# A wavelet and depthwise convolution on one core: weight tables for 16 channels written first, the other 80 in strips during the periods

## The chip, the cores and the metric

One core of a Trainium2 chip. The metric is the device time of one execution in microseconds (us). "Before" and "after" are medians over several executions.

## What is computed

x has 8 images, 96 channels and 224 x 224 pixels in fp32. Each channel is convolved on its own, with a 5 x 5 kernel and with a three-level Haar wavelet whose bands have 5 x 5 kernels of their own.

```python
g  = group_norm(x, 32 groups of 3 channels)          # no affine part
cur = g
for i in range(3):                                   # levels 0, 1, 2
    co  = haar2d(cur); cur = co[:, :, 0]             # ll, lh, hl, hh
    level[i] = dwconv5x5(co, wconv_w[i]) * wscale[i] # depthwise, 'SAME'
next_ll = 0
for i in reversed(range(3)):
    next_ll = ihaar2d(level[i] with ll += next_ll)
out = x + dwconv5x5(g, base_w) * base_scale + base_b + next_ll
```

## The kernel before

**Tiling.** Each image plane is cut into 14 row blocks of 16 rows; 14 x 8 images are 112 partitions, and one channel is a tile X[112, 3584]. X has six slots, so channel ch uses slot ch % 6. The convolution, with the Haar transform and its inverse folded in, becomes matmuls against banded weight tiles: TW0 (level 0 and base), TW1 and TW2 (levels 1 and 2), each doubled for two channels. Each fp32 operand is split into an fp16 high part and a low part, so a product is three matmuls.

**Weight tables.** The weight tiles of a channel are cut by DMA from three tables in HBM, table[0..2], one row a channel. At the start DVE computes a small padded patch ZP for all 96 channels, which lie on 96 partitions, and then the patch is copied 32 times into an SBUF image of each table ("spread", spread_places, L182): 32 entries at shifted places, each 96 x 480 fp16. Level 1's and level 0's images are spread by DVE (L574 to L576) into EB, which lies in X slots 3 to 5, and EA, which lies in XHL, the tile of the normalised, transposed input; level 2's by ACT (L364) into EC, a place of its own. A level-0 row is 15,360 fp16, the others are 18,528.

**The head on SP.** After the loads of channels 0 to 2 SP stores the first 16 rows of each table (L258), waits for the three, issues channel 0's weight loads (L262 to L264, 8 DMAs), then stores the other 80 rows of each (L266), waits for level 1's (L268) and loads channels 3 to 5 into slots 3 to 5 (L271, 12 DMAs). POOL waits for both level-0 stores (L329, L330) and then clears XHL's outer columns (L334); ACT waits for that before its first copy into XHL (L420).

**A period.** One period handles one channel on PE: level-0 and base products in five blocks (outer, inner, own), haar_1 and haar_2 make levels 1 and 2, the seven groups of transposes prepare the next channel, and level_2, own_1 and (in the next period) outer_1 are the deeper levels. ACT (L431 to L450) writes high halves (high_t, L373; high_1, L379; high_2, L384), normalises the next channel (L397), and takes the level-2 and level-1 results out of PSUM (n2_out, L404; n1_out, L410). In every third period it takes a root (L415). DVE writes low halves (low_t L549, low_1 L556, low_2 L562), adds each block's result to X (final, L572) and takes the statistics of channel ch + 4 (chan_stats, L508, eight pieces a channel); those of channels 3 and 4 come at the end of period 0 (L635). POOL adds the coarse levels to X (L316, L325).

**Order.** Every engine runs its list in the order written, with semaphores by hand. SP in period ch interleaves the weight loads of ch + 1, the stores of ch - 1 and the loads of ch + 5 (L274 to L291). PE's period begins by waiting for its weights (tw_in, L807).

Of the kernel before, what the change touches and what calls it, by code (L numbers as in the profile page):

```python
# [11 lines left out]
def build(nc, x, base_w, base_b, base_scale, wconv_w, wscale, ident_c, avg_c, haar0_c, haar1_c, out):  # L12
# [24 lines left out]
    FIRST = 16  # L37
# [11 lines left out]
    with ctx:  # L49
# [71 lines left out]
        table_in = [sem(f"table_in{lv}") for lv in range(LV)]  # L121
# [60 lines left out]
        def spread_places(lv):  # L182

            for q in range(4):
                rp, cp = q // 2, q % 2
                for c2 in range(8):
                    c = 2 * c2 + cp
                    entry = 16 * rp + c if lv == 0 else 16 * (c // 8) + 8 * rp + c % 8
                    src = ZP[:, lv, PATCH * q:PATCH * q + PATCH, :, 14 - 2 * c2:38 - 2 * c2]
                    place = entry * ENTRY[lv] + (EDGE if lv else 0)  # L190
                    yield PLACE[lv][:, place:place + PX].rearrange("p (n a b) -> p n a b", a=2, b=24), src

        @block.sync
        def _(sp):
# [60 lines left out]

            for lv in (1, 0, 2):
                sp.wait_ge(spread[lv], 1)
                sp.dma_start(table[lv].ap()[0:FIRST, :], PLACE[lv][0:FIRST, :]).then_inc(table_first[lv], 16)  # L258
# [6 lines left out]
            for lv in range(LV):  # L265
                sp.dma_start(table[lv].ap()[FIRST:C, :], PLACE[lv][FIRST:C, :]).then_inc(table_in[lv], 16)  # L266

            sp.wait_ge(table_in[1], 16)  # L268
# [3 lines left out]


            for ch in range(C):  # L274
                if ch + 1 == FIRST:
                    for lv in range(LV):
                        sp.wait_ge(table_in[lv], 16)
                more = not past_end(ch + 1)
                store = ch > 0
                load = store and not past_end(ch + 5)  # L280
                out_place = x_place(ch - 1) if store else 0
                in_place = x_place(ch + 5) if load else 0
                for q in range(PARTS + 1):

                    for turn, load_level in enumerate((load_tw0, load_tw2, load_tw1)):
                        if more and q == turn:
                            load_level(ch + 1)
                    if store and q < PARTS:
                        store_part(ch - 1, q, out_place)
                    if load and q > 0:  # L290
                        load_part(ch + 5, q - 1, in_place)  # L291

# [18 lines left out]
        def _(pool):  # L311
# [18 lines left out]
            pool.wait_ge(table_in[0], 16)  # L330
# [13 lines left out]
        def _(act):  # L344
# [19 lines left out]
            for dst, src in spread_places(2):  # L364
                op = nc.scalar.activation(dst, src, ACT.Copy)  # L365
# [50 lines left out]

            root(0)
# [13 lines left out]
            for ch in range(C):  # L431
# [8 lines left out]
                if more:  # L440
                    normalise(ch + 1, 1)
                    normalise(ch + 1, 2)
                    for g in range(4):
                        high_t(ch + 1, g)
                n2_out(ch)
                if more:
                    for g in (4, 5, 6):
                        high_t(ch + 1, g)
                if ch % GC == 1 and not past_end(ch + 2):
# [5 lines left out]
        def _(dve):  # L455
# [43 lines left out]
            def spread_table(lv):  # L499
                for dst, src in spread_places(lv):  # L500
# [72 lines left out]

            dve.wait_ge(edges_clear, 2)  # L574
            spread_table(1)
            spread_table(0)  # L576
# [11 lines left out]
            for ch in range(C):  # L588
                more = not past_end(ch + 1)
                stats = ch > 0 and not past_end(ch + 4)  # L590
                fresh = ch % GC == 1 and not past_end(ch + 2)
                if stats:
                    chan_stats(ch + 4, 0, 4)
                for h in range(2):
# [12 lines left out]
                if stats:  # L607
                    last = chan_stats(ch + 4, 7, 8)
                if more:
                    for g in (2, 3):  # L610
                        low_t(ch + 1, g).then_inc(t_low, 1)
                if fresh:
# [22 lines left out]
                if ch == 0:  # L635

                    chan_stats(3, 0, 8)
                    chan_stats(4, 0, 8)
# [275 lines left out]
```

## Time and profile before

| | us |
|---|---|
| median of 3 runs | 1908.8 |
| lowest, highest | 1908.79, 1924.05 |
| the profiled execution | 1929.6 |
| its span, first to last instruction | 1926.8 |
| its mean granted TensorE clock | 0.988 of full speed |

Times in the rows are us from the span's start. PE is TensorE's matmuls and PEld its weight loads, which overlap; DVE is VectorE, ACT ScalarE, POOL GpSimd, SPq the DMA issues of SyncE. Brackets at the end of a row hold the engine's idle time before it and what ended that. A matmul's end is modelled; "issue" is a wait for which the profile shows no releaser. DMA moved 364.77 MB at a mean of 189 GB/s.

### The profile page before, as it was taken

To read this page: it belongs to the slowest core of one execution; us is meant where nothing else is said; L and a number is where in the kernel's file an instruction comes from. 1 tells how busy PE (TensorE), PEld (TensorE's weight loads), DVE (VectorE), ACT (ScalarE), POOL (GpSimd) and SP (SyncE) were. 2 spreads that over 40 slices of the span, in tenths; PEclk is the share of its full clock that TensorE was granted. 3 is DMA by queue.
4 is the path that set the end of the run, shared out by engine and by line. 5 is a ranking of instruction groups with operands and counts; after the bars stand their busy time and mean duration, and the time that the engine had idled before them with its cause. 6 is when DMAs were issued, how large, how long until landed. Compare 5 with 4: busy or idle time off the path is not lost.

```text
span 1926.8 us, 92681 instructions
## 1 busy us (share of the span) xinstructions
PE 1790.6 (93%) x41696; PEld 1665.3 (86%) x41696; DVE 1485.9 (77%) x2790; ACT 983.0 (51%) x1520; POOL 962.4 (50%) x966
## 2 busy tenths in 40 slices
PE   0589999999999999999999999999999999999997
PEld 0478889889999998989998989989989898999996
DVE  7387778778888887878787878787868787878864
ACT  6345455545555554545454545455545554555552
POOL 0045454545455554545464545464646464646554
PEclk9999999999999999999999999999999999999998
DMA  7856667666767777676766776767767766677743
GB/s 160 267 144 181 196 189 202 179 200 187 206 192 201 196 197 202 183 208 174 201 187 180 198 201 185 208 180 197 194 187 192 201 190 182 189 203 197 199 128 110
DMA packets 148216, 364.77 MB, mean 189 GB/s; under 512 B 24656, under 2 KB 61520, under 8 KB 147536
## 3 DMA queue, kind: packets, MB, share of 16 engines
q1 hardware_dynamic: 147824, 358.86, 66.8%
q8 instruction: 330, 5.41, 1.2%
q14 instruction: 62, 0.51, 0.1%
HBM read 194.56 MB, written 164.20 MB: 186 GB/s over the span
## 4 chain that ended last, share of the span: by engine, by line
POOL 37%; issue 36%; PE 22%; DMA 2%; ACT 1%; DVE 1%; SPq 0%; DVEq 0%; POOLq 0%
POOL X L325 30%; PE O L683 13%; POOL N L316 8%; PE A L683 4%; PE S L676 3%; PE S L696 1%; ACT EC L365 1%; DMA table<-EC 1%; DMA table<-XHL 1%; PE S L708 0%; DMA TW<-table 0%; DMA out<-X 0%; DVE X L650 0%; POOL XHL L334 0%; SPq L228 0%
## 5 line engine op out<-in xcount | busy, mean ns | idle before, releaser
L683 PE MATMUL O<-TW,XHL 128*128 128x192 f16 (+3 forms) x24192 | 1155.7, 217 | 23.4 <-issue 12.8
L683 PEld LDWEIGHTS O<-TW,XHL 64*128 64x128 f16 (+1 forms) x24192 | 1016.3, 96 | 101.2 <-issue 62.3
L325 POOL TENSOR_TENSOR X<-X,N 112x448 f32<-112x448 f32 x762 | 764.2, 1042 | 7.5
L316 POOL TENSOR_TENSOR N<-N 112x448 f32<-112x448 f32 x192 | 194.6, 1035 | 888.9 <-ACT N L410 888.9
L549 DVE TENSOR_TENSOR XHL<-S,XHL 128x448 f16<-128x448 f32 x672 | 395.1, 619 | 277.1 <-ACT XHL L373 276.7
L373 ACT ACTIVATE XHL<-S 128x448 f16<-128x448 f32 x672 | 334.9, 542 | 421.0 <-PE S L676 314.0
L572 DVE SCALAR_TENSOR_TENSOR X<-O,X 112x896 f32<-112x896 f32 (+2 forms) x480 | 481.9, 1004 | 76.8 <-PE O L683 72.6
L508 DVE BATCH_NORM_STATS2 ST<-X 112x6 f32<-112x448 f32 x768 | 440.5, 615 | 20.9 <-DMA X<-in_x 19.0
L683 PE MATMUL A<-TW,XH 64*128 64x80 f16 (+5 forms) x8256 | 403.5, 199 | 21.6 <-issue 21.6
L397 ACT ACTIVATE XN<-X,NB,RG 112x1024 f32<-112x1024 f32 (+1 forms) x288 | 387.0, 1376 | 1.3 <-DVE SQ L544 1.3
L683 PE MATMUL A<-TW,XL 64*128 64x96 f16 (+6 forms) x4128 | 371.2, 199 | 8.0 <-issue 7.8
L676 PE MATMUL S<-ident,XN 112*128 112x112 f32 x2688 | 339.7, 265 | 30.9 <-ACT XN L397 26.1
L683 PEld LDWEIGHTS A<-TW,XH 64*128 64x128 f16 (+1 forms) x8256 | 341.1, 96 | 21.0 <-issue 20.8
L676 PEld LDWEIGHTS S<-ident,XN 112*128 112x128 f32 x2688 | 273.3, 143 | 35.1 <-ACT XN L397 26.9
L683 PEld LDWEIGHTS A<-TW,XL 64*128 64x128 f16 (+1 forms) x4128 | 246.0, 96 | 12.0 <-issue 11.8
L410 ACT ACTIVATE N<-A 112x896 f32<-112x896 f32 x96 | 88.1, 917 | 132.3 <-PE A L683 132.3
L404 ACT ACTIVATE N<-A,bias 112x224 f32<-112x224 f32 x96 | 43.0, 448 | 180.6 <-PE A L683 180.6
L556 DVE TENSOR_TENSOR XL<-S,XH 128x448 f16<-128x448 f32 x192 | 99.0, 558 | 22.7 <-ACT XH L379 22.4
L384 ACT ACTIVATE XH<-S 128x224 f16<-128x224 f32 x96 | 34.3, 358 | 156.9 <-PE S L708 156.9
L379 ACT ACTIVATE XH<-S 128x448 f16<-128x448 f32 x192 | 85.1, 494 | 6.8 <-PE S L696 6.5
L696 PE MATMUL S<-XHL,haar 128*32 128x448 f16 (+1 forms) x1536 | 82.9, 335 | 1.7 <-issue 1.6
L696 PEld LDWEIGHTS S<-XHL,haar 128*32 128x32 f16 x1536 | 32.2, 96 | 26.5 <-issue 3.9
(57 smaller groups left out, 297.0 us busy)
## 6 DMA issues: line engine op xcount, KB each, us to landing
X<-in_x SPq DMA_DIRECT2D x384, 392.0 KB
out<-X SPq DMA_DIRECT2D x384, 392.0 KB
TW<-table SPq DMA_DIRECT2D x384, 72.0 KB, 3.9
TW<-table SPq DMA_DIRECT2D x384, 30.0 KB, 3.5
table<-X SPq DMA_DIRECT2D x1, 2895.0 KB, 24.1
table<-EC SPq DMA_DIRECT2D x1, 2895.0 KB, 35.0
table<-XHL SPq DMA_DIRECT2D x1, 2400.0 KB, 14.3
table<-X SPq DMA_DIRECT2D x1, 579.0 KB, 15.0
```

The source lines that it names most:

```text
L316: op = nc.gpsimd.tensor_tensor(v, v, n, ALU.add)
L325: op = nc.gpsimd.tensor_tensor(v, v, n, ALU.add)
L373: nc.scalar.activation(XH[:, ch % 2, 4 * g:4 * g + 4, SHIFT:SHIFT + P], src, ACT.Copy).then_inc(t_high, 1)
L397: nc.scalar.activation(dst, src, ACT.Identity, scale=RG[0:P, 0:1], bias=NB[0:P, 0:1]).then_inc(norm_done, 1)
L410: nc.scalar.activation(N1[0:P, :].rearrange("p (b n) -> p b n", b=2), A2[0:P, :, 0:4 * HC], ACT.Copy, scale=0.5 / (S_X * S_W)).then_inc(n1 ...
L508: op = nc.vector.bn_stats(ST[0:P, 8 * (ch % GC) + c, :], X[0:P, ch % SLOTS, c * PIECE:(c + 1) * PIECE])
L549: return nc.vector.tensor_tensor(XL[:, ch % 2, 4 * g:4 * g + 4, SHIFT:SHIFT + P], src, XH[:, ch % 2, 4 * g:4 * g + 4, SHIFT:SHIFT + P], AL ...
L556: nc.vector.tensor_tensor(XL1[:, 4 * h:4 * h + n, SHIFT:SHIFT + P], src, XH1[:, 4 * h:4 * h + n, SHIFT:SHIFT + P], ALU.subtract).then_inc( ...
L572: nc.vector.scalar_tensor_tensor(t, o, 1.0 / (S_X * S_W), t, ALU.mult, ALU.add).then_inc(fin, 1)
L676: op = nc.tensor.transpose(bank[:, n * P:(n + 1) * P], XN[0:P, at_n:at_n + 128], ident[:, :])
L683: op = nc.tensor.matmul(bank, lhs, rhs, start=not begun[0], stop=True, skip_group_check=True)
L696: op = nc.tensor.matmul(dst, haar0[:, :], src, start=part == 0, stop=part == 1, skip_group_check=True)
```

## The change

Only the first 16 rows of each table are stored in the head, each row in four pieces, in the order of levels 0, 1, 2. The stores of the other 80 rows, and the waits of SP and POOL for them, are gone from there. Those rows leave in strips of eight entries (four strips a level), all of them out of EC: level 2's strips, spread in the head as before, after the last loads of periods 1 to 4, level 1's in periods 4 to 7 and level 0's in 8 to 11. For levels 1 and 0 ACT spreads the patch anew into EC, one strip of eight copies a period in periods 3 to 10: three copies ahead of n2_out, three ahead of the seventh high_t and two behind it. The loads of channels 3 to 5 follow channel 0's weight loads at once. DVE spreads level 0 first, and takes the statistics of channel 3 at the start of period 0 and those of channel 4 around its third and fourth low_t.

```diff
--- before.py
+++ after.py
@@ -34,7 +34,9 @@
     EPS = 1e-5
     PX = PATCH * 2 * 24
     EDGE = 2 * 48
-    FIRST = 16
+    FIRST, PIECES = 16, 4
+    STRIP = 8
+    STRIPS = 32 // STRIP
     PXE = PX + EDGE
 
     BLOCKS = [(0, 3), (3, 6), (6, 9), (9, 12), (12, NJ)]
@@ -118,7 +120,8 @@
         patch_done = sem("patch_done")
         spread = [sem(f"spread{lv}") for lv in range(LV)]
         table_first = [sem(f"table_first{lv}") for lv in range(LV)]
-        table_in = [sem(f"table_in{lv}") for lv in range(LV)]
+        strip_ready = sem("strip_ready")
+        strip_out = [sem(f"strip_out{k}") for k in range(STRIPS)]
         haar_done = sem("haar_done")
         x_in = [[sem(f"x_in{s}{q}") for q in range(PARTS)] for s in range(SLOTS)]
         stored = [sem(f"stored{q}") for q in range(PARTS)]
@@ -179,16 +182,32 @@
         def s_bank(g):
             return S[S_OF[f"t{g}"]]
 
-        def spread_places(lv):
-
-            for q in range(4):
-                rp, cp = q // 2, q % 2
-                for c2 in range(8):
-                    c = 2 * c2 + cp
-                    entry = 16 * rp + c if lv == 0 else 16 * (c // 8) + 8 * rp + c % 8
-                    src = ZP[:, lv, PATCH * q:PATCH * q + PATCH, :, 14 - 2 * c2:38 - 2 * c2]
-                    place = entry * ENTRY[lv] + (EDGE if lv else 0)
-                    yield PLACE[lv][:, place:place + PX].rearrange("p (n a b) -> p n a b", a=2, b=24), src
+        def spread_places(lv, tile, entries=range(32)):
+
+            for entry in entries:
+                rp, c = (entry // 16, entry % 16) if lv == 0 else (entry // 8 % 2, 8 * (entry // 16) + entry % 8)
+                c2, q = c // 2, 2 * rp + c % 2
+                src = ZP[:, lv, PATCH * q:PATCH * q + PATCH, :, 14 - 2 * c2:38 - 2 * c2]
+                place = entry * ENTRY[lv] + (EDGE if lv else 0)
+                yield tile[:, place:place + PX].rearrange("p (n a b) -> p n a b", a=2, b=24), src
+
+
+
+        def strip_leaving(ch):
+            if 1 <= ch <= STRIPS:
+                yield 2, ch - 1
+            if STRIPS <= ch < 2 * STRIPS:
+                yield 1, ch - STRIPS
+            if 2 * STRIPS <= ch < 3 * STRIPS:
+                yield 0, ch - 2 * STRIPS
+
+        def strip_spread(ch):
+
+            n = ch - STRIPS + 1
+            return (1 - n // STRIPS, n % STRIPS) if 0 <= n < 2 * STRIPS else None
+
+        def strip_entries(k):
+            return range(STRIP * k, STRIP * k + STRIP)
 
         @block.sync
         def _(sp):
@@ -252,29 +271,35 @@
                 for q in range(PARTS):
                     load_part(ch, q, x_place(ch))
 
-
-            for lv in (1, 0, 2):
+            for lv in range(LV):
                 sp.wait_ge(spread[lv], 1)
-                sp.dma_start(table[lv].ap()[0:FIRST, :], PLACE[lv][0:FIRST, :]).then_inc(table_first[lv], 16)
+                n = TABLE[lv] // PIECES
+                sp.dma_start(table[lv].ap()[0:FIRST, :].rearrange("c (k n) -> c k n", n=n),
+                             PLACE[lv][0:FIRST, 0:TABLE[lv]].rearrange("c (k n) -> c k n", n=n)).then_inc(table_first[lv], 16)
             sp.wait_ge(pads_clear, 4)
             for lv in range(LV):
                 sp.wait_ge(table_first[lv], 16)
             load_tw0(0)
             load_tw1(0)
             load_tw2(0)
-            for lv in range(LV):
-                sp.dma_start(table[lv].ap()[FIRST:C, :], PLACE[lv][FIRST:C, :]).then_inc(table_in[lv], 16)
-
-            sp.wait_ge(table_in[1], 16)
+
             for ch in range(GC, SLOTS):
                 for q in range(PARTS):
                     load_part(ch, q, x_place(ch))
 
+            def store_strip(lv, k):
+                if lv < 2:
+                    sp.wait_ge(strip_ready, (1 - lv) * STRIPS + k + 1)
+                n0, n1 = STRIP * k * ENTRY[lv], STRIP * (k + 1) * ENTRY[lv]
+                if lv > 0 and k == STRIPS - 1:
+                    n1 += EDGE
+                sp.dma_start(table[lv].ap()[FIRST:C, n0:n1], EC[FIRST:C, n0:n1]).then_inc(strip_out[k], 16)
+
 
             for ch in range(C):
                 if ch + 1 == FIRST:
-                    for lv in range(LV):
-                        sp.wait_ge(table_in[lv], 16)
+                    for k in range(STRIPS):
+                        sp.wait_ge(strip_out[k], LV * 16)
                 more = not past_end(ch + 1)
                 store = ch > 0
                 load = store and not past_end(ch + 5)
@@ -289,6 +314,8 @@
                         store_part(ch - 1, q, out_place)
                     if load and q > 0:
                         load_part(ch + 5, q - 1, in_place)
+                for lv, k in strip_leaving(ch):
+                    store_strip(lv, k)
 
             for q in (1, 0, 2, 3):
                 store_part(C - 1, q, x_place(C - 1))
@@ -327,7 +354,6 @@
 
 
             pool.wait_ge(table_first[0], 16)
-            pool.wait_ge(table_in[0], 16)
             for b in range(2):
                 for t in (XH, XL):
                     for m0, m1 in ((0, SHIFT), (SHIFT + P, MCOL)):
@@ -361,7 +387,7 @@
 
             act.wait_ge(patch_done, 1)
             act.wait_ge(edges_clear, 4)
-            for dst, src in spread_places(2):
+            for dst, src in spread_places(2, EC):
                 op = nc.scalar.activation(dst, src, ACT.Copy)
             op.then_inc(spread[2], 1)
             for t in (XH1, XL1, XH2, XL2):
@@ -413,6 +439,14 @@
             def root(group):
                 wait(act, var_ready, group + 1)
                 nc.scalar.activation(SQ[0:P, 1:2], SQ[0:P, 0:1], ACT.Sqrt).then_inc(root_done, 1)
+
+            def spread_strip(lv, k, n0, n1):
+
+                for gone in range(k + 1) if lv == 0 else (k,):
+                    act.wait_ge(strip_out[gone], (2 - lv) * 16)
+                for dst, src in spread_places(lv, EC, strip_entries(k)[n0:n1]):
+                    op = nc.scalar.activation(dst, src, ACT.Copy)
+                return op
 
             root(0)
             normalise(0, 0)
@@ -442,10 +476,19 @@
                     normalise(ch + 1, 2)
                     for g in range(4):
                         high_t(ch + 1, g)
+                strip = strip_spread(ch)
+                if strip is not None:
+                    spread_strip(*strip, 0, 3)
                 n2_out(ch)
                 if more:
-                    for g in (4, 5, 6):
+                    for g in (4, 5):
                         high_t(ch + 1, g)
+                if strip is not None:
+                    spread_strip(*strip, 3, 6)
+                if more:
+                    high_t(ch + 1, 6)
+                if strip is not None:
+                    spread_strip(*strip, 6, STRIP).then_inc(strip_ready, 1)
                 if ch % GC == 1 and not past_end(ch + 2):
                     root(group_of(ch) + 1)
 
@@ -497,7 +540,7 @@
             dve.wait_ge(patch_done, 1)
 
             def spread_table(lv):
-                for dst, src in spread_places(lv):
+                for dst, src in spread_places(lv, PLACE[lv]):
                     op = nc.vector.tensor_copy(dst, src)
                 op.then_inc(spread[lv], 1)
 
@@ -571,9 +614,9 @@
                 o = O2[pair(ch, v)][0:P, :, 0:8 * (e1 - e0)].rearrange("p b (r w) -> p b r w", r=8)
                 nc.vector.scalar_tensor_tensor(t, o, 1.0 / (S_X * S_W), t, ALU.mult, ALU.add).then_inc(fin, 1)
 
+            spread_table(0)
             dve.wait_ge(edges_clear, 2)
             spread_table(1)
-            spread_table(0)
             for ch in range(GC):
                 op = chan_stats(ch, 0, 8)
             stats_mean(op, 0)
@@ -587,10 +630,13 @@
 
             for ch in range(C):
                 more = not past_end(ch + 1)
+
                 stats = ch > 0 and not past_end(ch + 4)
                 fresh = ch % GC == 1 and not past_end(ch + 2)
                 if stats:
                     chan_stats(ch + 4, 0, 4)
+                if ch == 0:
+                    chan_stats(3, 0, 8)
                 for h in range(2):
                     low_1(ch, h)
                 final(ch, 0)
@@ -606,9 +652,13 @@
                         low_t(ch + 1, g).then_inc(t_low, 1)
                 if stats:
                     last = chan_stats(ch + 4, 7, 8)
+                if ch == 0:
+                    chan_stats(4, 0, 4)
                 if more:
                     for g in (2, 3):
                         low_t(ch + 1, g).then_inc(t_low, 1)
+                if ch == 0:
+                    chan_stats(4, 4, 8)
                 if fresh:
                     stats_mean(last, group_of(ch) + 1)
                 final(ch, 3)
@@ -632,10 +682,6 @@
                     op.then_inc(t_low, 1)
                     if fresh:
                         stats_scale(ch + 2, group_of(ch) + 1)
-                if ch == 0:
-
-                    chan_stats(3, 0, 8)
-                    chan_stats(4, 0, 8)
 
 
             wait(dve, n1_evac, at(1, C - 1, 1))
```

## Rows read from the trace of the kernel before

**Rows 1.** The page's part 1: busy us, share of span, instructions of each engine.
```profile
PE 1790.6 (93%) x41696; PEld 1665.3 (86%) x41696; DVE 1485.9 (77%) x2790; ACT 983.0 (51%) x1520; POOL 962.4 (50%) x966
```
**Rows 2.** Waits of PE, whole span: total us, times, longest.
```profile
PE A L683 <- issue: 29.4, 23, 3.7
PE S L676 <- ACT XN L397: 26.1, 3, 20.9
...
PE O L683 <- DMA TW<-table: 8.8, 4, 7.6
```
**Rows 3.** Timeline 39 to 66: start us, us, engine, line, operation, idle before.
```profile
42.20 1.70 SPq L222 DMA_DIRECT2D TW<-table  x4
...
42.23 1.75 PE L676 MATMUL S<-ident,XN 112*128 112x112 f32 x8 [3.04 <-ACT XN L397]
...
46.52 0.58 SPq L266 DMA_DIRECT2D table<-XHL  x1
...
60.90 3.37 POOL L334 MEMSET XHL<- 128x224 f16 x8 [60.46 <-DMA table<-XHL]
62.70 0.98 ACT L373 ACTIVATE XHL<-S 128x448 f16<-128x448 f32 x2 [20.52 <-POOL XHL L334]
```
**Rows 4.** Timeline 66 to 150, rows of period 0 and the gap behind it.
```profile
71.21 15.46 SPq L205 DMA_DIRECT2D X<-in_x  x12
...
73.56 0.87 PE L683 MATMUL O<-TW,XHL 64*128 64x80 f16 x18 [1.39 <-DVE XHL L549]
...
76.99 1.04 DVE L556 TENSOR_TENSOR XL<-S,XH 128x448 f16<-128x448 f32 x2 [3.58 <-ACT XH L379]
...
85.54 1.15 DVE L549 TENSOR_TENSOR XHL<-S,XHL 128x448 f16<-128x448 f32 x2
...
88.82 1.09 DVE L572 SCALAR_TENSOR_TENSOR X<-O,X 112x896 f32<-112x896 f32 x1
...
89.69 2.49 SPq L228 DMA_DIRECT2D TW<-table  x4
...
93.58 0.39 PEld L676 LDWEIGHTS S<-ident,XN 112*128 112x128 f32 x4
...
95.34 10.62 DVE L508 BATCH_NORM_STATS2 ST<-X 112x6 f32<-112x448 f32 x20
...
102.56 0.86 PE L683 MATMUL O<-TW,XHL 64*128 64x80 f16 x18 [7.65 <-DMA TW<-table]
```
**Rows 5.** Windows: busy us of each engine, granted clock, DMA share, GB/s.
```profile
82.70:98.00 15.30, 11.20 (x233) 10.68 (x227) 10.30 (x17) 5.59 (x10) 0.00 (x0) 1.00 0.87 259
98.00:102.50 4.50, 0.00 (x0) 0.00 (x0) 4.50 (x10) 0.00 (x0) 0.00 (x0) 0.68 0.12 39
...
182.70:190.50 7.80, 7.80 (x217) 6.84 (x216) 7.32 (x21) 5.00 (x8) 5.29 (x6) 1.00 0.31 72
```
**Rows 6.** Timeline of ACT: the N copies and the gaps in a period.
```profile
105.06 0.92 ACT L410 ACTIVATE N<-A 112x896 f32<-112x896 f32 x1 [10.29 <-PE A L683]
...
125.13 0.92 ACT L410 ACTIVATE N<-A 112x896 f32<-112x896 f32 x1 [1.44 <-PE A L683]
...
143.36 0.92 ACT L410 ACTIVATE N<-A 112x896 f32<-112x896 f32 x1 [1.51 <-PE A L683]
...
184.13 0.92 ACT L410 ACTIVATE N<-A 112x896 f32<-112x896 f32 x1 [0.57 <-PE A L683]
...
197.15 0.45 ACT L404 ACTIVATE N<-A,bias 112x224 f32<-112x224 f32 x1 [1.68 <-PE A L683]
...
200.36 0.54 ACT L373 ACTIVATE XHL<-S 128x448 f16<-128x448 f32 x1 [1.70 <-PE S L676]
```
**Rows 7.** Timeline of PE: the first matmuls of a later period.
```profile
182.70 0.54 PE L683 MATMUL O<-TW,XHL 64*128 64x80 f16 x18
```
**Rows 8.** Timeline 0 to 90: ACT spreads the level-2 table.
```profile
11.32 15.89 ACT L365 ACTIVATE EC<-ZP 96x480 f16<-96x480 f16 x32
```
**Rows 9.** One line's instructions: durations (min, median, max), first and last start.
```profile
L404 ACT ACTIVATE N<-A,bias x96: 447/448/451, 91.0 to 1909.9; 112x224 f32<-112x224 f32 x96
```

## Prediction

> **What bounds the kernel now.** I read the page's busy shares first, then PE's waits, then the start in order of time. PE is busy 93% of the span and DVE 77%, ACT 51% [rows 1]: a period (one channel) is PE's, and the rest is cover. Its waits say where PE is not the bound. Two of them lie in the head alone: 26.1 us for the normalised input in front of transposes (3 times, the longest 20.9) and 8.8 us for weight tiles (longest 7.6); a third, "issue", is spread over the whole run, 29.4 us in 23 places before one group [rows 2]. So what the change is worth is read from the first 103 us, and what it costs from the periods that follow.
>
> The first hold: ACT has channel 0's first quarter normalised and PE has transposed it by 43.98, but ACT can't write the high halves into XHL, since the level-0 table of all 96 channels still lies there. SP issues the store of channels 16 to 95 only at 46.52, after the eight weight loads that begin at 42.20. POOL waits for it until 60.90, clears the columns, and ACT goes on at 62.70 after 20.52 idle [rows 3]. The second hold: the level-1 table lies in X's slots 3 to 5, so the twelve loads of channels 3 to 5 are issued from 71.21; channel 1's eight weight loads stand behind them on SP's queue, the last issued by 92.18, land when PE resumes at 102.56, and PE has been idle 7.65 us [rows 4]. PE's granted clock falls in that idle stretch (mean 0.68, from 2.4 to 1.2 GHz) [rows 5].
>
> **The change, part by part.** *Columns.* POOL now waits only for the level-0 store of 16 channels. That one is on record: the weight loads at 42.20 wait for all three small stores, so it has landed by then, and its 3.37 us of clearing need not be through before the first transposes. I expect the store, now first of three, well before. Then the two high copies run when PE delivers: four of the eight transposes that start at 42.23 and take 1.75 are ready near 43.1, the last at 43.98, so the second copy (half of 0.98, plus about 0.1 of handover) ends at 44.6 instead of 63.68 [rows 3]. Gain 19.0. Everything up to period 0 follows at the same distances: it starts at 73.56 - 19.0 = 54.5 [rows 4]. Channel 0's weight loads are issued until 46.5 as before, so 8 us of cover are left for them to land in.
>
> *Twelve loads and the second wait.* They follow the weight loads at 46.5 and no large store competes. Period 0 ran from 73.56 to the matmul idle that began at 94.91, 21.35 long; after, it ends near 75.9. Channel 1's weights: the loads took 15.46 to issue (until 86.67) and the eight weight loads 5.5 more (until 92.18), so the last is issued at 46.5 + 20.9 = 67.4 or sooner. By data: twelve loads of 112 x 896 fp32 are 4.8 MB, with 0.4 of weights 5.2 MB, at the 259 GB/s of 82.7 to 98 some 20 us, thus through by 66.7 [rows 4, 5]. Both are ahead of 75.9, so the 7.65 goes.
>
> *The clock.* With it goes the slow restart. The N copy of channel 0 begins 105.06 - 102.56 = 2.50 after the period's first matmul; at full clock it is 184.13 - 182.70 = 1.43. The next pitch is 20.07 and the one after 18.23 [rows 4, 6, 7]. That makes 1.07 + 1.84 = 2.9. The Trainium skill (TensorE: Matmul & The Clock Gate, section "What's actually happening") says that the default state is half rate and that activity releases it. By that rule period 0, which again follows idle time, keeps its slow opening; the trace agrees in that it is 21.35 long against a pitch of 18.23.
>
> *Statistics of channels 3 and 4.* 20 pieces took 10.62 in the idle gap, 0.53 each [rows 4]. Sixteen move into period 0, where DVE is the nearest rival of PE. Channel 3's eight (4.3) start as the period does and stand in front of the level-1 low halves, which came 3.4 into it (76.99, behind 3.58 idle): these are 0.8 late, within the slack that DVE's idle shows. Channel 4's first four (2.1) start after the low halves that end at 86.69. In the old trace's times: they end at 88.8, the next two low halves (1.15) at 90.0, the second four at 92.1, the fourth output addition (1.09, at 88.82 before) at 93.2 and the low half behind it, on which the seventh group of transposes waits, with its handover at about 93.95. The transposes began near 93.6 [rows 4]: 0.35 late. Cost 0.35; bounds 0 and, with no cover at all, 16 x 0.53 = 8.5. The last four of the 20 are channel 5's and take the place that other periods give them.
>
> *Copies on ACT.* One copy is 15.89 / 32 = 0.497 [rows 8]. Eight of them in periods 3 to 10, 64 in all, 31.8 us. They stand as 3, 3 and 2 before instructions ahead of which ACT is idle for 1.68, 1.70 and 1.44 [rows 6]; they need 1.49, 1.49 and 0.99. In a period with a root the last gap is 0.57 (at 184.13): root and N copy may then be 0.4 late, and the N copy's user on PE, the level-2 products, comes half a period later. Behind the first three n2_out waits, and behind it PE's level-1 products; a handover of 0.1 or 0.2 too much disappears in the fifth block's matmuls. The semaphore waits are for strips sent two periods earlier. Cost 0; bounds 0 and 31.8.
>
> *Strips on SP.* Twelve stores of 80 rows, 0.61 or 0.74 MB, 8.4 MB in all, come behind a period's last load and ahead of the next channel's weight loads. What is behind them are weights wanted a period later, and then an output store that waits for POOL anyway. DMA is at 0.31 and 72 GB/s in that part of a period (182.7 to 190.5) [rows 5]: the data goes there. The direct price is 0. But they add 17 to 20% to the 3.6 MB of a period (four loads and four stores of 0.40, weights 0.4). The L404 starts, 91.0 and 1909.9, are 95 pitches apart; 1818.9 less 95 x 18.23 less the 10.6 of gap and clock is 76.5, thus 0.8 a period [rows 9], and PE's "issue" waits make up much of it. If it grows with the traffic: 0.8 x 0.2 x 11 periods = 1.8. I take 1.8; bounds 0 and one longest issue wait of 3.7 for each strip, 44.4 [rows 2].
>
> The Trainium skill (Runtime: NRT & Kernel Launch, section "Instruction fetch mechanics") says that an engine's instructions come by its own DMA queue in 16 KiB blocks, and calls that hidden. If those waits are fetches, the 29.4 us of rows 2 speak against "hidden"; by the rule the strips would cost nothing and the sum would be 1.8 less.
>
> **Sum.** -19.0 - 7.65 - 2.9 + 0.35 + 1.8 = -27.4 against the profiled execution (span 1926.8, 1929.6 with what surrounds it): span about 1899.4. The median of the runs shown is 1908.8, some 21 below that execution; the head is the same there, so 1908.8 - 27.4 = 1881.4.
>
> **Rivals.** *The weight wait moves and stays.* From the last weight issue to PE's resumption 10.4 us passed before (92.18 to 102.56). If that lag holds, 67.4 + 10.4 = 77.8: PE idles 1.9 and the clock may cost up to 2.9 again: 1883 to 1886. Against it, the lag was backlog of a table store still draining. Chance 0.12.
> *The small stores, now in four pieces a row, or channel 0's weights come late.* With over 5 us of cover little reaches PE; if 5 do, 1886. Chance 0.05.
> *The steady part stalls differently.* The runs before reach from 1908.79 to 1924.05; every later instruction is shifted against the transfers, and a rise of 15.3 gives 1896.7. Chance 0.15; a luckier one, 9 lower, 0.06.
> *Copies on ACT are not hidden.* All 31.8 on the path give 1913.2. It speaks against this that each group is shorter than its gap. The gain is spent from 0.43 of each copy on. Chance 0.04.
> *The other side: each strip holds up PE's instructions.* Twelve waits of 3.7 us give 1879.6 + 44.4 = 1924.0, slower; from 2.4 a strip on the gain is gone, from 4.0 it is slower by over 1%. For it: PE does wait for "issue" in a full queue; against it, the quiet slice. Chance 0.03.
> My forecast, all of the head and small change behind it, 1876 to 1886, has 0.55.
>
> **How the numbers follow.** Low end: 1881.4 less the 1.8, less the 3.1 by which period 0 exceeds a pitch, less some luck: 1872. High end: the first three rivals, 1896. This leaves about 2 in 10 out. One per cent, 19 us, is about what this measurement can tell from no change; 1889.7 is its border. Faster by more than that has 0.84, within 0.13, slower 0.03.
>
> **What would show it.** ACT's first two high copies at 43 to 45 and not 62.7; POOL's clearing before 42; period 0's first matmul at 54 to 55; no DMA wait above 1 us at period 1's first matmul and clock 1.0 there; the channel-0 N copy near 77. In periods 3 to 10, pitches of L404 near 18.2 with copies in the gaps. It is wrong if PE waits for n2_evac or the seventh transposes in those periods, if the first weight tiles become the last thing period 0 waits for, or if "issue" waits bunch in the first eleven periods.

## The result and the profile after

| | before | after |
|---|---|---|
| median of 20 runs each, us | 1914.9 | 1903.7 |
| lowest, highest | 1903.8, 1932.9 | 1892.4, 1913.3 |
| ratio after / before, 95% interval | | 0.9949 (0.9924 to 0.9974) |
| profiled execution: span | 1926.8 | 1894.5 |

The change makes the kernel faster, but by 11 us at the median (0.5% by the ratio), not by 27: the time lies above the range of 1872 to 1896. (The median of before is 6 us above that of the three runs which the forecast started from; the forecast's step of 27.4 would have led to 1887.5.) The two profiled executions are 32 us apart, since that of before lies 15 us above its median and that of after 7 us below; so only stretches of the two traces are compared here, not their spans.

The head in the profile after, in order of time (start, us, engine, line, operation, idle before it):

```profile
33.25 3.36 POOL L360 MEMSET XHL<- 128x224 f16 x8 [32.81 <-DMA table<-XHL]
...
43.34 1.21 ACT L399 ACTIVATE XHL<-S 128x448 f16<-128x448 f32 x2 [1.18 <-PE S L722]
...
47.34 10.26 SPq L224 DMA_DIRECT2D X<-in_x  x12
...
54.43 0.86 PE L729 MATMUL O<-TW,XHL 64*128 64x80 f16 x18 [1.39 <-DVE XHL L592]
...
59.72 2.49 SPq L247 DMA_DIRECT2D TW<-table  x4
...
72.13 0.26 PE L729 MATMUL O<-TW,XHL 64*128 64x80 f16 x5 [2.19 <-issue]
...
78.13 0.54 PE L729 MATMUL O<-TW,XHL 64*128 64x80 f16 x18
```

Both holds are gone. POOL clears the columns from 33.25 and ACT's first two high copies start at 43.34, where they stood at 62.70 [rows 3]. Period 0 starts at 54.43 against 73.56, and period 1 at 78.13 with no idle before it, against 102.56 behind 7.65 idle [rows 4].

What the head is worth, and what the periods cost, is read from one instruction that every period has, ACT's copy of N (n1_out). It runs 1.43 us into PE's next period: that of channel 0 at the start of period 1 marks the end of the head, that of channel 12 at the start of period 13 the end of the strips. In the trace after:

```profile
79.56 0.92 ACT L436 ACTIVATE N<-A 112x896 f32<-112x896 f32 x1 [1.51 <-PE A L729]
...
320.42 0.92 ACT L436 ACTIVATE N<-A 112x896 f32<-112x896 f32 x1 [2.55 <-PE A L729]
```

and in a second trace of the kernel before (on another chip; in the first they start at 105.06 [rows 6] and 335.69):

```profile
105.56 0.92 ACT L410 ACTIVATE N<-A 112x896 f32<-112x896 f32 x1 [10.37 <-PE A L683]
...
331.60 0.92 ACT L410 ACTIVATE N<-A 112x896 f32<-112x896 f32 x1 [2.30 <-PE A L683]
```

Twelve periods took 230.6 and 226.0 us before, 228.3 in the mean. They took 240.9 after, and 242.1 and 248.2 in two more traces of the changed kernel, 243.7 in the mean. So 25.7 us are gained ahead of the first mark (105.3 less 79.6) and 15.4 are given back behind it. The 10.3 left agree with the 11 us of the medians.

Where PE spent the time shows in windows over the last eleven of these periods (busy us of PE, PEld, DVE, ACT, POOL, granted clock, DMA share, GB/s), first the two traces of the kernel before,

```profile
125.10:335.70 210.60, 204.24 (x4787) 190.13 (x4781) 166.38 (x300) 109.02 (x169) 110.59 (x110) 0.99 0.68 191
124.80:331.60 206.80, 202.89 (x4787) 188.57 (x4781) 167.41 (x305) 109.14 (x169) 110.59 (x110) 1.00 0.70 196
```

then the second and third of the changed kernel (its first is shown below, in the experiment without the strip stores):

```profile
98.40:321.90 223.50, 208.14 (x4781) 190.95 (x4777) 166.93 (x304) 140.78 (x232) 110.48 (x110) 0.98 0.74 217
98.30:327.60 229.30, 209.44 (x4787) 192.93 (x4783) 167.25 (x303) 140.44 (x233) 110.38 (x110) 0.98 0.74 213
```

In the mean PE is idle for 16.6 us where it was for 5.1, and busy for 208.4 where it was for 203.6, with the same matmuls at a lower mean clock. Of the idle time, waits for weights make 6.4, 7.9 (7.1 of it up to 320) and 4.7 us in the three traces (none before), waits without a releaser ("issue") 7.8, 5.8 and 14.6 (6.2 and 3.8 before), and waits for DVE 1.4 at most. The growth is thus 6.3 us of weight waits, some 4.8 of slower clock and some 4.4 of "issue" waits, the last no larger than what differs between traces of one kernel.

PE's waits from 75 to 320 in the trace after (total, times, longest), with DVE's wait for X among them:

```profile
DVE ST L551 <- DMA X<-in_x: 11.2, 10, 2.8
...
PE O L729 <- DMA TW<-table: 6.4, 4, 3.7
...
PE A L729 <- issue: 4.3, 3, 2.0
PE O L729 <- issue: 3.3, 4, 1.1
```

After the head the kernel before had no wait of PE for weights from 103 to 345 us. This one has four, in periods with strips. The longest lies behind the one period in which two strips leave, here SP's queue from 155.9:

```profile
155.93 4.17 SPq L224 DMA_DIRECT2D X<-in_x  x2
160.14 1.00 SPq L296 DMA_DIRECT2D table<-EC  x2
161.19 7.58 SPq L241 DMA_DIRECT2D TW<-table  x4
168.81 0.88 SPq L233 DMA_DIRECT2D out<-X  x1
169.73 1.80 SPq L247 DMA_DIRECT2D TW<-table  x2
171.57 0.85 SPq L233 DMA_DIRECT2D out<-X  x1
172.89 0.86 SPq L224 DMA_DIRECT2D X<-in_x  x1
173.80 1.20 SPq L247 DMA_DIRECT2D TW<-table  x2
```

and what PE and DVE do then, by the timelines of the two engines:

```profile
178.16 1.15 DVE L551 BATCH_NORM_STATS2 ST<-X 112x6 f32<-112x448 f32 x2 [2.85 <-DMA X<-in_x]
...
178.51 0.83 PE L729 MATMUL O<-TW,XHL 64*128 64x80 f16 x18 [3.71 <-DMA TW<-table]
```

Four weight loads take SP 7.58 us to issue where they took about 2 before. Everything behind them in SP's list comes later for it, and the last two weight loads of channel 6 are issued until 175.00, when its period is due at 174.8 (the texts on record below call them channel 5's). PE waits 3.71 us and restarts at the lower clock: busy us of the engines, granted clock, DMA share and GB/s from 174 to 182,

```profile
174.00:178.00 4.00, 0.80 (x19) 0.66 (x17) 0.62 (x1) 1.52 (x3) 0.00 (x0) 1.00 0.85 241
178.00:182.00 4.00, 3.49 (x86) 3.14 (x90) 1.91 (x4) 0.92 (x1) 0.03 (x1) 0.57 0.82 268
```

and this period is 24.6 us long (156.38 to 180.98 by the N copies).

### The profile page after: what moved, and what is told of

It is laid out like the page before. It is cut to its first block, busy times and chain, and to the rows that moved or that the text cites. A ratio compares the mean times of both kernels' runs of the same rounds, so it can differ in the third digit from the quotient of the medians.

```text
span 1894.5 us, 92764 instructions
## 1 busy us (share of the span) xinstructions
PE 1786.4 (94%) x41696; PEld 1659.9 (88%) x41696; DVE 1485.2 (78%) x2790; ACT 1013.6 (54%) x1584; POOL 961.1 (51%) x966
## 4 chain that ended last, share of the span: by engine, by line
POOL 38%; issue 37%; PE 22%; DMA 1%; DVE 1%; SPq 0%; DVEq 0%; POOLq 0%; ACT 0%
POOL X L352 30%; PE O L729 13%; POOL N L343 8%; PE A L729 4%; PE S L722 3%; PE S L742 1%; DMA table<-XHL 1%; PE S L754 0%; DVE XHL L544 0%; DMA TW<-table 0%; DMA out<-X 0%; DVE X L696 0%; POOL XHL L360 0%; DMA XN<-in_base_scale 0%; DVE XN L522 0%
## 5 line engine op out<-in xcount | busy, mean ns | idle before, releaser
L729 PE MATMUL O<-TW,XHL 128*128 128x192 f16 (+3 forms) x24192 | 1155.3, 217 | 24.6 <-issue 16.2
L722 PE MATMUL S<-ident,XN 112*128 112x112 f32 x2688 | 339.7, 265 | 12.6 <-ACT XN L423 7.0
L729 PEld LDWEIGHTS A<-TW,XH 64*128 64x128 f16 (+1 forms) x8256 | 338.8, 96 | 11.2 <-issue 10.9
L722 PEld LDWEIGHTS S<-ident,XN 112*128 112x128 f32 x2688 | 272.6, 143 | 18.9 <-ACT XN L423 7.8
## 6 DMA issues: line engine op xcount, KB each, us to landing
table<-X SPq DMA_DIRECT2D x1, 579.0 KB, 14.6
```

The source lines that it names most:

```text
L722: op = nc.tensor.transpose(bank[:, n * P:(n + 1) * P], XN[0:P, at_n:at_n + 128], ident[:, :])
L729: op = nc.tensor.matmul(bank, lhs, rhs, start=not begun[0], stop=True, skip_group_check=True)
```

## The experiments

Three sets, each on one chip with its own runs of the kernel before. "Twelve periods" is the time from the N copy of channel 0 to that of channel 12 in the one trace of the kernel; "median" is against the median of before on that chip (1927.8, 1912.8 and 1928.1).

The kernel before, run again beside itself, came out 5.1 us apart in the median, so medians that lie no further apart aren't told from each other.

| run | N copy of channel 0 | twelve periods | PE's waits for weights, 75 to 320 | median - before | ratio (95%) |
|---|---|---|---|---|---|
| before, again | 105.56 | 226.0 | 0 behind the head | +5.1 | 1.0014 (0.9979 to 1.0048) |
| changed, second trace | 79.85 | 242.1 | 7.1 | -8.9 | 0.9965 (0.9935 to 0.9995) |
| changed, third trace | 79.44 | 248.2 | 4.7 | -16.3 | 0.9894 (0.9843 to 0.9945) |
| no strip stores | 79.06 | 228.4 | 0 | -22.3 | 0.9884 (0.9830 to 0.9937) |
| no copies on ACT | 79.76 | 241.2 | 9.9 | -14.2 | 0.9919 (0.9884 to 0.9954) |
| neither: the head only | 82.62 | 227.1 | 0 | -23.5 | 0.9847 (0.9800 to 0.9894) |
| strips issued by ACT | 82.26 | 240.3 | 0 | -19.7 | 0.9898 (0.9848 to 0.9947) |
| the same, again | 81.63 | 231.3 | 0.6 | -15.2 | 0.9899 (0.9865 to 0.9933) |
| strips behind the weight loads | 79.33 | 246.4 | 0 | -1.7 | 0.9998 (0.9966 to 1.0030) |
| one strip a period | 81.66 | 241.0 | 2.7 | -15.5 | 0.9924 (0.9896 to 0.9952) |
| small strips, from SP | 81.70 | 230.6 | 0.4 | -18.9 | 0.9896 (0.9856 to 0.9936) |
| small strips, from ACT | 80.61 | 230.5 | 0 | -32.0 | 0.9821 (0.9790 to 0.9853) |

**Without the strip stores.** The loop over strip_leaving and the waits for strip_out are out, and the weights of a later channel are read from an earlier row:

```diff
-                for lv, k in strip_leaving(ch):
-                    store_strip(lv, k)
...
-                for gone in range(k + 1) if lv == 0 else (k,):
-                    act.wait_ge(strip_out[gone], (2 - lv) * 16)
...
-                    src = bass.AP(table[0], ch * TABLE[0], [[PX, 32], [1, PX]])
+                    src = bass.AP(table[0], (ch % FIRST) * TABLE[0], [[PX, 32], [1, PX]])
```

> Part left out: the twelve strip stores are not made, so channels 16 to 95 take the weight rows of channels 0 to 15 (the same loads, other rows); ACT's 64 copies stay. Theory A (the strips' data in SP's DMA queue holds up the weight and X loads behind it, and PE waits for weights): the 3.71 us wait for weights near 178 and the other two are gone, the N copy of channel 12 starts near 310 instead of 320, and the median is 8 to 12 us below the changed kernel. Theory B (ACT's copies hold PE up): no change, within 2 us of the changed kernel. Theory C (the loss is PE's own issue waits, that come by chance): the N copy of channel 12 within 3 us of 320.

```profile
79.06 0.92 ACT L431 ACTIVATE N<-A 112x896 f32<-112x896 f32 x1 [1.51 <-PE A L722]
...
307.44 0.92 ACT L431 ACTIVATE N<-A 112x896 f32<-112x896 f32 x1 [1.51 <-PE A L722]
```

Twelve periods are back at 228.4, the mean of the kernel before, with all 64 copies in place, and no wait for weights is left. (Channels 0 to 15 read their own rows here too, so up to the mark nothing else differs.) The windows over eleven of them, first this run,

```profile
97.60:307.40 209.80, 204.37 (x4781) 190.02 (x4777) 167.06 (x304) 139.94 (x232) 110.55 (x110) 0.99 0.69 193
```

then the changed kernel:

```profile
98.10:320.40 222.30, 207.68 (x4783) 191.51 (x4777) 167.47 (x304) 140.11 (x232) 110.42 (x110) 0.98 0.75 219
```

The same work takes 12.5 us longer with the strips' bytes under way: PE is idle for 14.6 us and not 5.4, and busy for 3.3 us more. SP's queue in the same period, whose N copy starts at 156.34 here and at 156.38 in the changed kernel:

```profile
151.24 2.97 SPq L224 DMA_DIRECT2D X<-in_x  x2
154.25 1.93 SPq L241 DMA_DIRECT2D TW<-table  x4
161.50 0.88 SPq L233 DMA_DIRECT2D out<-X  x1
162.42 1.83 SPq L247 DMA_DIRECT2D TW<-table  x2
164.30 0.85 SPq L233 DMA_DIRECT2D out<-X  x1
165.89 0.87 SPq L224 DMA_DIRECT2D X<-in_x  x1
166.80 1.19 SPq L247 DMA_DIRECT2D TW<-table  x2
```

The last weight load is issued by 167.99, 7.0 us earlier than with two strips, and the period that needs it starts near 173.5 (N copy at 174.96, less 1.43). That is the whole slack: 5.5 us from the issue to the use, in which the load has still to land. The 7.0 us aren't all made by the two strips of this period. SP's X loads come 4.7 us later already (155.93 against 151.24), part of it since PE's period was 2.1 us longer in the run without the stores (22.26 against 20.18), the rest with the strips before. So SP has nothing left of the idle 5.3 us (156.18 to 161.50) in which the run without them waits for POOL.

**Without the copies on ACT.**

```diff
-                strip = strip_spread(ch)
+                strip = None
...
-                if lv < 2:
-                    sp.wait_ge(strip_ready, (1 - lv) * STRIPS + k + 1)
```

> Part left out: ACT's 64 copies in periods 3 to 10, so that the strips of levels 1 and 0 hold level 2's numbers; the twelve strip stores stay where they are. Theory A (strips in the queue): as slow as the changed kernel, within 3 us, with the weight waits at channels 5 and later still there. Theory B (copies hold PE up): 8 to 12 us faster than the changed kernel.

```profile
79.76 0.92 ACT L434 ACTIVATE N<-A 112x896 f32<-112x896 f32 x1 [1.51 <-PE A L727]
...
320.95 0.92 ACT L434 ACTIVATE N<-A 112x896 f32<-112x896 f32 x1 [1.59 <-PE A L727]
```

241.2, as in the changed kernel, and more waits for weights, not fewer (9.9 us). The copies cost nothing that shows; all of the charge goes with the stores.

**The head only.** Both edits above together.

> Part left out: strip stores and ACT's copies both, channels 16 to 95 take the weight rows of channels 0 to 15. What is left is the head alone. Theory A: equal to the run without strip stores within 2 us, 22 to 27 us faster than the kernel before, ratio near 0.987. If the head were worth less than its 25.5 us in the median: 10 to 15 us faster than before, and the strips are not the cause.

227.1 for twelve periods and 23.5 us below the kernel before: the head's gain, read from one trace as 25.7, does reach the end of the kernel. Its N copy of channel 0 starts 3 us later than that of the changed kernel, though the head is the same and period 0 starts at 54.42: PE's "issue" wait in period 0, 2.19 us in the trace after, is 5.16 here.

**Strips issued by ACT.** The store moves from the end of SP's period to the end of ACT's, so that it goes through another DMA queue:

```diff
-                sp.dma_start(table[lv].ap()[FIRST:C, n0:n1], EC[FIRST:C, n0:n1]).then_inc(strip_out[k], 16)
+                act.dma_start(table[lv].ap()[FIRST:C, n0:n1], EC[FIRST:C, n0:n1]).then_inc(strip_out[k], 16)
```

> The twelve strip stores are issued by ACT, each at the end of the same period, in place of SP; nothing is left out. Theory A in its narrow form (first in, first out on SP's queue): the weight loads no longer stand behind a strip, the four level-0 weight loads of channel 5 issue in about 2 us instead of 7.6, no weight wait above 1 us, 6 to 10 us faster than the changed kernel. Theory A in its wide form (the bytes themselves are too many for the DMA engines in those periods): SP's issue is still slow and the gain under 3 us.

> The strips of full size issued by ACT again, now beside the changed kernel. Narrow form of theory A (what costs is that weight loads stand behind a strip in one queue): 6 to 10 us faster than the changed kernel. Wide form (0.6 to 0.74 MB more in one period delay X loads and fetches too, from whatever queue): 0 to 4 us faster.

The weight waits go (0 and 0.6 us in all). The time doesn't follow. In the third set, where the changed kernel ran beside it, the medians are 1913.0 and 1911.8; its twelve periods took 240.3 once, in an execution 17 us above its own median, and 231.3 once, in one at its median. The two measures disagree, and how much the other queue gains stays open. In the first trace PE waits for "issue" 10.7 us in all and DVE 12.8 for X; in the second it is 2.6 and 12.6. Nor does SP's issue come free: its four weight loads still take up to 6.6 us in the first trace and 3.5 in the second, though no strip stands in SP's list. The weights' place behind a strip is thus one way in which the strips cost, not the only one. The Trainium skill (Trainium Kernel Development and Optimization, section "Key Constraints") says that DMAs of all queues run on the same 16 engines, so that another issuing engine saves issue time alone; the two equal medians agree with it.

**Strips behind the weight loads.** On SP, in the same period, but after the last weight load:

```diff
                             load_level(ch + 1)
+                            if q == 2:
+                                for lv, k in strip_leaving(ch):
+                                    store_strip(lv, k)
```

> Each strip is issued by SP in the same period, but behind the last weight load of the next channel and ahead of the third output store, not ahead of the weight loads. Theory A narrow (the weights' place in the queue is what costs): PE's weight waits fall under 1.5 us in all, median 4 to 8 us below the changed kernel. Theory A wide (the bytes as such): the weight waits go, but waits for X loads and issue waits take their place, gain under 3 us.

PE's and DVE's waits from 75 to 320:

```profile
DVE ST L552 <- DMA X<-in_x: 27.1, 21, 5.4
...
PE S L755 <- DVE XL L600: 9.3, 6, 4.1
```

No wait for weights is left, and the kernel is as slow as before the change. Now SP's later X loads stand behind the strip. DVE waits for them at the start of a period with its statistics, and behind the statistics in its list are the level-1 low halves, on which haar_2 (L755) waits. The trade was foreseen as a possible one; that it would be worse than the place ahead of the weights was not.

**One strip a period.** Levels 1 and 0 leave and are spread a period later, so that period 4 sends one strip:

```diff
-            if STRIPS <= ch < 2 * STRIPS:
-                yield 1, ch - STRIPS
+            if STRIPS < ch <= 2 * STRIPS:
+                yield 1, ch - STRIPS - 1
...
-            n = ch - STRIPS + 1
+            n = ch - STRIPS
```

> Levels 1 and 0 leave and are spread one period later, so that no period sends two strips (periods 4 and 8 did not both do so: 4 did); all else as changed. Theory A: the wait of 3.7 us for channel 5's weights goes and with it the slow clock behind it, about 4 to 6 us of the loss; the smaller waits near channels 11 and 12 stay. Against it, if copies or fetches by chance made that period long: no difference.

The 3.7 us wait is gone, smaller ones stay (2.7 in all), and the median is 6.6 us below that of the changed kernel, though the two intervals overlap. The twelve periods of its trace are no shorter; that execution took 1907.3, 10 above its own median, so the trace settles nothing here.

**Small strips.** On top of the last edit, strips of 4 entries and 64 rows, 0.25 or 0.29 MB for 0.61 or 0.74, in periods 1 to 24 (the text on record says 23), from a head that stores 32 rows:

```diff
-    FIRST, PIECES = 16, 4
-    STRIP = 8
+    FIRST, PIECES = 32, 4
+    STRIP = 4
...
-                    spread_strip(*strip, 0, 3)
+                    spread_strip(*strip, 0, 2)
```

> 32 rows of each table are stored in the head instead of 16, and strips have 4 entries and 64 rows (0.25 to 0.30 MB instead of 0.61 to 0.74), in periods 1 to 23; ACT copies four a period. Theory A: a strip of 0.3 MB delays the weight loads by about 1 us, within their slack, so no weight waits in periods 1 to 23 and 8 to 12 us below the changed kernel, as with the head alone; the head may start up to 2 us later since its small stores have twice the bytes. Theory B (each additional strip or copy has a fixed price): worse than the changed kernel.

230.6 for twelve periods, 0.4 us of waits for weights, DVE's waits for X back at 3.5, and four weight loads are issued in 2 us in most periods. The median is 18.9 us below the kernel before and 9.9 below the changed kernel on the same chip. The head doesn't pay for its larger stores: period 0 starts at 54.41, and the N copy comes at 81.70 because the "issue" wait in period 0 is 3.79.

> Small strips (4 entries, 64 rows, one a period in periods 1 to 24, 32 rows stored in the head) issued by ACT. Wide form of theory A: the size is what counts, so it is within 3 us of the same strips issued by SP, 16 to 22 us faster than before. If the queue counted as well, another 3 us or more on top; if a DMA issue on ACT held its copies up, slower than from SP.

The same from ACT's queue, in the third set: 32.0 us below before and 15.8 below the changed kernel, the fastest version tried. The twelve periods are as long as from SP:

```profile
80.61 0.92 ACT L426 ACTIVATE N<-A 112x896 f32<-112x896 f32 x1 [1.51 <-PE A L729]
...
311.06 0.92 ACT L426 ACTIVATE N<-A 112x896 f32<-112x896 f32 x1 [1.02 <-PE A L729]
```

Only eleven of the 24 small strips have left by the mark of channel 12. By the N copy of channel 25 all have, and from that of channel 0 to it these two runs take 478.4 and 483.6 us, against 478.3 and 471.4 in the kernel before, 484.3 and 473.6 in the two runs without strip stores, and 488.4, 492.9 and 496.1 in the changed kernel. So a charge of the small strips isn't told from none by these traces, and that of the large ones is still there.

Whether the queue adds something for small strips isn't settled, as the two ran on different chips, and the changed kernel's own gain was 8.9 on the one and 16.3 on the other. These versions change three things at once (bytes a period, rows in strips, no doubled period); which of them does most was not taken apart.

**The two kernels again,** beside the others:

> The changed kernel itself, unaltered, so that it stands beside the others on one chip. All theories: 10 to 15 us below the kernel before, and weight waits of PE of 3 to 8 us in all in the first 320 us.

> The changed kernel, unaltered, beside the next two. All theories: N copy of channel 12 between 317 and 323, weight waits of PE of 6 to 8 us in the first 320 us, 7 to 13 us faster than before.

> The kernel before, unaltered, for a second trace of it beside the others. Theory A with the head's gain as read from the first traces: its N copy of channel 0 starts near 105 and that of channel 12 between 331 and 338, so that the 12 periods cost it at most 6 us beyond 18.23 each; if it came out near 342, part of what the strips are charged with would be chance.

The changed kernel's third trace took 248.2 for twelve periods, later than any theory said (channel 12's N copy at 327.6); the kernel before came out at 331.6, on the low side of what was written, so that the strips' charge of 15.4 isn't made by one unlucky trace of before.

## Why the prediction was wrong

*The columns.* Right. ACT's first two high copies end near 44.55 (44.6 forecast) and period 0 starts at 54.43 (54.5): -19.1.

*The second wait.* Right. The last of channel 1's weight loads is issued by 62.21, not 67.4, as the twelve loads took 10.26 to issue instead of 15.46. PE doesn't wait: -7.65.

*The clock.* The direction was right. The N copy of channel 0 starts 1.43 behind the period's first matmul, as forecast, and the next pitch is 18.52 after, against 20.07 and 19.26 in the two traces before: 0.7 to 1.6 us, not 1.84.

*The statistics in period 0.* Sized at +0.35. Period 0 is 23.70 long instead of 21.35, so 2.35 longer, 1.2 of it because the "issue" wait in it was 2.19 instead of 1.01:

```profile
90.49 0.27 PE L683 MATMUL O<-TW,XHL 64*128 64x80 f16 x5 [1.01 <-issue]
```

Behind that wait the granted clock is 0.72 in the mean (72.1 to 78.1), where it was 1.00 before, and over the whole period PE is busy 21.3 us for the same 391 matmuls, where it was 20.1; that is the rest. No PE wait for the seventh group of transposes shows, so the statistics themselves cost nothing that shows. The sum had no term for this wait. It stands ahead of the same five matmuls in every trace: 1.01 and 1.28 in the two of the kernel before, 1.63 to 5.16 in the twelve with the new head. The wait and the clock behind it are most of why the N copy of channel 0 came at 79.6, not at the 77.7 that follow from the forecast (105.06 - 19.0 - 7.65 - 1.07 + 0.35).

*The copies on ACT.* Right: no cost shows in the runs without them (241.2 with the stores, 227.1 without). The first three of period 4 and the n2_out behind them in the trace after:

```profile
148.00 1.58 ACT L448 ACTIVATE EC<-ZP 96x480 f16<-96x480 f16 x3
149.80 0.45 ACT L430 ACTIVATE N<-A,bias 112x224 f32<-112x224 f32 x1 [0.22 <-PE A L729]
```

n2_out still waits for PE, 0.22 us where it waited 1.68 [rows 6].

*The strips on SP: the step that failed.* It gave the stores a direct price of 0, because "what is behind them are weights wanted a period later, and then an output store that waits for POOL anyway", and 1.8 us for fetches. The runs show 15.4 us: 243.7 against 228.3 for twelve periods, and 228.4 as soon as the stores alone are gone. Three things were wrong in that sentence. The weights are wanted one period later if one looks at the first four; SP's list interleaves the last ones with the output stores, so that they are issued only 5.5 us ahead of their use. The price of a strip is not its own issue of 0.54 us but that of the loads behind it, 3.3 to 7.6 us for four loads that took 2 in most periods. And the X loads of that list, on which DVE's statistics open the next period, had little slack either: DVE already waited for X in the trace before, and these waits went from 4.1 and 3.1 us in its two traces (100 to 345) to 11.2, 21.5 and 14.3 (75 to 320). In the changed kernel DVE's lateness reaches PE with 1.4 us at most; it is in the run with the strips behind the weight loads that it costs, 10.4 us. The sum also had no term for the clock behind a wait, which the head's own second wait had priced at 2.9: PE is busy 4.8 us longer. The windows of the trace before told of a quiet slice of 7.8 us with a share of 0.31 [rows 5]; the strips fill it (182.0 to 188.5 in the trace after: 0.82 and 245 GB/s), and what used to follow comes later.

*The 1.8 us for fetches.* No run shows that the strips lengthen the "issue" waits. In the twelve periods they are 7.8, 5.8 and 14.9 us in the changed kernel and 6.9 and 3.8 in the kernel before, but 2.3 in the run with the stores and no copies, and 5.1 and 3.8 without the stores. A growth of 4 us in the mean is as large as the spread, and leaves open whether some of the 15.4 is theirs.

*The rivals.* By its number the third came nearest: a steady part that stalls 15.3 us more, for 1896.7. That is luck. It put the rise down to instructions that shift against the transfers, as they do from one execution to another, and the run without the strip stores has the same shift and no rise (228.4). By its mechanism the other side came nearest, each strip holding PE up, with 44.4 us and another carrier, the instruction fetches. The Trainium skill (Runtime: NRT & Kernel Launch, section "Instruction fetch mechanics") makes the fetch hidden; waits without a releaser exist in each trace here, 34 to 63 us in all on PE, and whether they are fetches no run took apart.

In sum: forecast -29.2 for the head and its restart, +1.8 for the strips. Of the 29.2, 27.4 lie ahead of the first mark, where 25.7 were measured; behind it +15.4 were measured, the shorter restart included, where the forecast says 0. Thus -10.3, and -11.3 by the medians.

## What to carry to other kernels

A transfer put into a queue costs what stands behind it in that queue's list, and the slack to ask for is that of the last load of the list, from its issue to its use, not of the first. When a large write leaves a cold start for the steady state, its size per period counts: 0.61 to 0.74 MB a period gave back 15 of 26 us, while 0.25 to 0.29 MB gave back about 2 by the same mark, and nothing that stands out of the spread once all of it had left. Another issuing engine doesn't take the bytes away: four weight loads on SP still took up to 6.6 us to issue with the strips on ACT. And an early mark (here the N copy of channel 12), read from two or three traces of each kernel, tells 15 us that whole executions, which spread over 20 to 40 us, hide; one trace of each doesn't, as one kernel came out at 240.3 and 231.3.

## What the runs showed of the hardware

Four weight loads of 72 KB took SP 1.9 to 2.0 us to issue in most periods of the kernel before (up to 3.2 in some), 3.3 to 5.1 behind one strip in the three traces of the changed kernel, and 6.8 to 7.6 behind two: the issue itself is held up while earlier data is under way, and with it all that SP does next. A strip of 720 KB landed 5.9 us after its issue at the median.

The waits of PE without a releaser vary in length from one execution to the next, and so does the clock behind them; the one of period 0 stands at the same matmuls in all fourteen traces. In the run without strip stores PE stood still for 1.96 us ahead of 150.30; the granted clock was 0.50 from 151 to 153 and is 0.81 in the mean from 152 to 157. The kernel before spread from 1890.8 to 1934.2 us over 29 executions on one chip, and its median went from 1912.8 to 1928.1 from chip to chip, both more than this change is worth.
